# Moving VectorE's SBUF-only work of a fused attention and feed-forward kernel to ScalarE and GpSimd

## The chip, the cores and the metric

One Trainium2 chip, 8 cores. Each core runs the same program on its own 2 of the 16 sequences, with no talk between cores. The time is the device time in microseconds (us) of the slowest core. A core has TensorE (PE: matrix products; its weight loads are shown apart as PEld), VectorE (DVE), ScalarE (ACT), GpSimd (POOL) and SyncE (SP, which issues the DMAs here). The engines run side by side, each through its own list in order, and wait for each other by semaphores. SBUF is the working memory, PSUM the small memory that PE writes its products to; POOL reads and writes SBUF only.

## The reference, cut to what matters

For x of 16 x 1024 x 256, all in f32:

```
xn = (x - mean) / sqrt(var + 1e-5)                       # over the 256 features
q  = up_q(c) + rope(rot_q(c)),  c = xn @ Wd_q + b        # rope: x0*cos - x1*sin, x1*cos + x0*sin
k  = up_k(d) + rope(xn @ Wk_r), d = xn @ Wd_kv + b
v  = d @ Wu_v + b
s  = softmax(q k^T / sqrt(16 + 128 + 128)) v @ Wo + bo   # 16 heads of 16 features
t(u, w) = (u / (rms(u) + 1e-8)) @ ternary(w)^T           # ternary: sign(w) where |w| > half of mean |w|
g  = silu(t(gelu(t(xn, w_up)), w_down))                  # 256 -> 1024 -> 256
out = x + s * g
```

The first ternary layer needs xn divided by its own rms, which is called y below; the second one needs the rms of the 1024 hidden values of each token, which is taken from a sum of their squares.

## The kernel before, in words

The program has two parts. `project` (the part that the change touches) makes q, k, v and the gate g; `attend` then does the scores, the exponentials and the products with v, and writes the output. A third part in higher precision runs only if a limit was passed, and does not run here.

`project` works on blocks of 512 tokens, numbered m = 0 to 3 (two blocks for each of the core's two sequences). Each block has 8 slots, one for each 128-row slice f = 0 to 7 of the 1024 hidden values. The order of every engine is written out by hand in `first_slots` (f = 0 to 3), `second_slots` (f = 4 to 7), `last_slots` and `slots`. In the first four slots of block m, the rest of the attention inputs of block m is made (`with_rest`, `read_values`), block m - 1's products with w_down end (`down`), and the normalised input of block n = m + 1 is transposed (`transpose_xn`, read by `read_xT`). In the last four, block n's compressed inputs (`compress`), angle parts (`with_angles`) and the transposes of y (`transpose_y`) follow. In every slot PE makes a slice (`up`), and then:

- `hidden` (ACT): gelu in place in PSUM, then the square into SBUF, then the upper half-precision part into SBUF, three operations;
- `lower_hidden` (DVE): the rest of the slice, PSUM minus the upper part, which frees the PSUM bank for the slice after next;
- `add_squares` (POOL): adds the square to a running sum `sq_sum`, one chain of 7 additions a block;
- `sum_of_squares` (PE): after the last of them, products of the sum with ones; `mean_square` (DVE) reads the result from PSUM.

The other PSUM results share three banks in turn (`PAIR`): a product that wants a bank waits (`claim`) until the one three places before it in that list has been read. For the two halves of block n's transposed input, in blocks m > 0, these are `with_rest` of the third rest product and `mean_square`.

The factors of the normalisation go over two engines: `statistics` and `variances` (DVE), `roots` (POOL, powers of a half), then `factors`, six DVE operations on 128 x 4 values. `normalise` (ACT, L690) makes xn from x in SBUF by scale and shift; `scale_for_hidden` (DVE, L873) makes y from x in SBUF, four operations of 128 x 256; `upper_part` (ACT) and `lower_part` (DVE, L880) split y into two half-precision parts. `with_angles` takes each angle product from PSUM twice, once times cosine and once times sine. `largest` (DVE) takes the largest absolute value of q and k. `rotate` and `lower_heads` (POOL) finish the rotation and take the lower half-precision part of q and k. `gate_scale` (DVE) and `root_of_mean` (POOL) make the factor of the gates, which `gates` (ACT) apply.

SP stores q and k of each block, and, once blocks 0 and 1 have been stored, loads them for `attend` as 48 transfers (`load_group`) ahead of the stores of block 2 in its queue.

Of the kernel before, what the change touches and what calls it, by code (L numbers as in the profile page):

```python
# [14 lines left out]
F16 = mybir.dt.float16  # L15
# [6 lines left out]
P = 128  # L22
# [182 lines left out]
def build_program(nc, x, pack0, pack1, pack2, buv, wo, bo, wup, wdn, cos, sin, eye16, out):  # L205
# [5 lines left out]
    with ExitStack() as ctx:  # L211
# [17 lines left out]
        with ExitStack() as part1:  # L229
            def sb(name, shape, dt=F32):  # L230
# [15 lines left out]
            for name in ("wdq", "wdkv", "wuq", "wqr", "wuk"):  # L246
# [35 lines left out]
def project(nc, sem, sb, ctx, B, c, v_ones, gate, qk_max, shared, sc, sources, wup, wdn, x, halves_d, full_d):  # L282
# [7 lines left out]
    SQ_RING = 3  # L290
# [21 lines left out]
    ln = {k: sb(f"ln_{k}", [P, NT]) for k in ("rstd", "rms", "rmse", "r", "c2", "shift")}  # L312
    ln |= {k: sb(f"ln_{k}", [P, 2, NT]) for k in ("var", "root")}
# [32 lines left out]
    gelu_done, hhi_ready, sq_ready, sum_step = sem("gelu_done"), sem("hhi_ready"), sem("sq_ready"), sem("sum_step")  # L346
# [127 lines left out]
    def _(pe):  # L474
# [196 lines left out]
    def _(act):  # L671
# [11 lines left out]
        def normalise(n):  # L683

            act.wait_ge(ln_step, LN_STEPS * n + LN_STEPS)
# [40 lines left out]
        def gates(m, function):  # L726
            act.wait_ge(r_ready, m + 1)
# [13 lines left out]
        def hidden(m, f):  # L741
# [4 lines left out]
            if f == 0:  # L746
# [1043 lines left out]
```

## Time and profile before

| what | us |
|---|---|
| median of 3 runs (453.73 to 454.97) | 454.55 |
| the profiled execution | 453.76 |
| its span on the slowest core (8 cores: 449.0 to 451.9) | 451.9 |
| PE busy over the span | 382.7 |
| ACT busy | 334.5 |
| DVE busy | 196.8 |
| POOL busy | 113.2 |

The profiled execution's own time is 1.9 us more than the span, which runs from the first to the last instruction. `project` takes the span from its start to about 181 us; `attend` the rest, with ACT's exponentials (L1540) as its longest work. The profile lists for each engine what it did when, how long it sat idle ahead of an instruction, and which engine's semaphore ended that wait; "issue" stands where it names no releaser. PEclk is the granted clock of TensorE as a share of full speed: 1.0 is 2.4 GHz, 0.5 is 1.2 GHz.

### The profile page before, as it was taken

The page shows a single profiled execution, that of the slowest core. Times are in us where ns is not written, and L with a number is a line of the kernel's source. Part 1 is how long each engine was busy: PE and PEld are TensorE (multiplying, and loading weights), DVE is VectorE, ACT ScalarE, POOL GpSimd, SP SyncE. Part 2 cuts the span into 40 slices and gives each one's busy share as a digit, 9 for nine tenths or more (in the row PEclk, how much of TensorE's full clock was granted, in tenths as well). Part 3 has the DMA queues.
Part 4 walks back from the last instruction along what each step waited for, and adds up shares of the span by engine and source line. Part 5 has one row for each costly group of instructions (what it writes and reads, how often), then busy time and mean ns, then how long its engine had stood idle before and what let it go on. Part 6 is the DMA issues. An engine that isn't in the chain of part 4 may idle for free.

```text
span 451.9 us, 6332 instructions; the slowest of 8 cores (449.0 to 451.9 us)
## 1 busy us (share of the span) xinstructions
PE 382.7 (85%) x2366; PEld 139.8 (31%) x2366; DVE 196.8 (44%) x344; ACT 334.5 (74%) x421; POOL 113.2 (25%) x80
## 2 busy tenths in 40 slices
PE   6894599699699985999888888888889998888890
PEld 5442255455465653211111111111112221111260
DVE  4597986677648663122000006304511220066822
ACT  2447256466375558699999999999998889999700
POOL 4046266556636752000000000080000000006211
PEclk9696599899799999799999999999999999999997
DMA  7744201345800400200300402504200124032002
GB/s 206 172 156 143 89 0 49 139 115 135 198 25 0 159 29 6 48 1 0 51 0 13 107 0 46 166 2 106 84 1 23 43 49 73 1 56 93 16 27 73
DMA packets 24437, 30.50 MB, mean 67 GB/s; under 512 B 5104, under 2 KB 17200, under 8 KB 24400
## 3 DMA queue, kind: packets, MB, share of 16 engines
q1 hardware_dynamic: 24400, 30.04, 25.3%
q8 instruction: 20, 0.33, 0.3%
q14 instruction: 17, 0.14, 0.1%
HBM read 15.50 MB, written 10.55 MB: 58 GB/s over the span
## 4 chain that ended last, share of the span: by engine, by line
ACT 27%; PE 22%; issue 5%; DVE 5%; DVEq 0%
ACT probs L1540 27%; PE sums L1410 12%; PE scores L1444 4%; PE shared L1419 2%; DVE raw L1563 2%; DVE den_s L1585 2%; PE shared L168 1%; PE sums L1450 1%; PE scores L1481 1%; PE scores L1480 0%; DVE o L1588 0%; PE scores L1513 0%; PE sums L1419 0%; DVE den_max L1581 0%; PE scores L1498 0%
## 5 line engine op out<-in xcount | busy, mean ns | idle before, releaser
L1540 ACT ACTIVATE probs<-scores 128x1024 f32<-128x1024 f32 x256 | 236.5, 1150 | 12.9 <-PE scores L1444 12.6
L1410 PE MATMUL sums<-probs,v_ones 128*32 128x512 f32 x1024 | 136.4, 604 | 25.4 <-ACT probs L1540 19.3
L1444 PE MATMUL scores<-stack_q,stack_k 49*128 49x512 f16 x512 | 78.3, 384 | 3.5 <-PEq L229 3.5
L1563 DVE COPY raw<-sums 128x512 f32<-128x512 f32 x16 | 11.1, 691 | 125.5 <-PE sums L1410 125.5
L1716 POOL TENSOR_TENSOR gated_bias<-gate_s,bo_s 128x1024 f32<-128x1024 f32 x4 | 9.5, 2382 | 223.9 <-DMA x_r<-in_x 223.6
L744 ACT ACTIVATE bank<-bank 128x512 f32<-128x512 f32 x32 | 18.8, 586 | 53.9 <-PE bank L503 53.8
L1444 PEld LDWEIGHTS scores<-stack_q,stack_k 49*128 49x128 f16 x512 | 14.7, 94 | 106.4 <-ACT probs L1540 94.4
L1410 PEld LDWEIGHTS sums<-probs,v_ones 128*32 128x32 f32 x1024 | 20.6, 107 | 87.0 <-ACT probs L1540 81.7
L1069 POOL TENSOR_TENSOR sq_sum<-sq_sum,sq 128x512 f32<-128x512 f32 x28 | 35.7, 1276 | 43.6 <-ACT sq L756 43.6
L503 PE MATMUL bank<-yT,wup_t 128*128 128x512 f16 x128 | 35.4, 402 | 1.6 <-DVE h_parts L896 1.6
L567 PE MATMUL bank<-wdn_t,h_parts 128*128 128x256 f16 x256 | 34.5, 282 | 2.0 <-DVE h_parts L896 1.6
L503 PE MATMUL bank<-xT,pack 128*128 128x512 f32 x64 | 33.2, 655 | 1.3 <-DVE xT L885 1.3
L567 PEld LDWEIGHTS bank<-wdn_t,h_parts 128*128 128x128 f16 x256 | 25.6, 101 | 15.7 <-issue 8.6
L1585 DVE RECIPROCAL den_s<-den_s 128x256 f32<-128x256 f32 (+1 forms) x16 | 28.0, 1752 | 0.5
L896 DVE TENSOR_TENSOR h_parts<-bank,h_parts 128x512 f16<-128x512 f32 x32 | 21.9, 686 | 13.6 <-ACT h_parts L760 13.0
L503 PE MATMUL bank<-ct,pack 128*128 128x512 f32 x48 | 24.5, 599 | 1.0 <-DVE rot_q L921 1.0
L487 PE MATMUL bank<-pack,xn 128*128 128x128 f32 x32 | 7.8, 403 | 14.1 <-issue 8.1
L503 PEld LDWEIGHTS bank<-yT,wup_t 128*128 128x128 f16 x128 | 13.0, 104 | 19.7 <-issue 9.9
L760 ACT CAST h_parts<-bank 128x512 f16<-128x512 f32 x32 | 18.5, 579 | 0.0
L690 ACT ACTIVATE xn<-x_s,ln_shift,ln_rstd 128x256 f32<-128x256 f32 x16 | 8.3, 594 | 12.6 <-DVE ln_c L842 12.6
L756 ACT ACTIVATE sq<-bank 128x512 f32<-128x512 f32 x28 | 16.7, 597 | 0.9
L503 PEld LDWEIGHTS bank<-xT,pack 128*128 128x128 f32 x64 | 13.1, 213 | 13.9 <-issue 13.1
(129 smaller groups left out, 375.6 us busy)
## 6 DMA issues: line engine op xcount, KB each, us to landing
stack_q<-q_halves SPq DMA_DIRECT2D x48, 64.0 KB, 2.2
stack_k<-k_halves SPq DMA_DIRECT2D x48, 64.0 KB, 2.2
q_full<-rot_q SPq DMA_DIRECT2D x4, 512.0 KB, 3.7
k_full<-rot_k SPq DMA_DIRECT2D x4, 512.0 KB, 4.0
x_r<-in_x SPq DMA_DIRECT2D x4, 512.0 KB, 4.6
out<-x_r SPq DMA_DIRECT2D x8, 256.0 KB, 2.2
den_s<-raw SPq DMA_DIRECT2D x28, 64.0 KB, 2.3
o<-raw SPq DMA_DIRECT2D x28, 64.0 KB, 2.3
```

The source lines that it names most:

```text
L503: last = nc.tensor.matmul(out, w, m, start=(j == 0), stop=(j == len(pairs) - 1))
L567: last = nc.tensor.matmul(out, h_parts[:, i, f, t * P:(t + 1) * P], c["wdn"][:, f], start=(f == 0 and i == 0 and t % 2 == 0), stop=(f == K ...
L744: nc.scalar.activation(h, h, ACT.Gelu).then_inc(gelu_done, 1)
L756: nc.scalar.activation(sq[:, s % SQ_RING], h, ACT.Square).then_inc(sq_ready, 1)
L760: nc.scalar.copy(h_parts[:, 0, f], h).then_inc(hhi_ready, 1)
L896: nc.vector.tensor_tensor(h_parts[:, 1, f], region("up", m, f), h_parts[:, 0, f], ALU.subtract).then_inc(rd["up"], 1)
L1069: nc.gpsimd.tensor_tensor(total, total, sq[:, ((KF - 1) * m + f - 1) % SQ_RING], ALU.add).then_inc(sum_step, 1)
L1410: last = nc.tensor.matmul(sums[32 * j:32 * j + 32], v_ones[:, b, s % KT, g * GH + j], probs[:, s % 2, j], start=(s % KT == 0), stop=(s % K ...
L1444: mm = nc.tensor.matmul(scores[:, slot(G, s, i), r], sc.stack["k"][rows, g, col, s % KT * P:(s % KT + 1) * P], sc.stack["q"][rows, g, col, ...
L1540: nc.scalar.activation(probs[:, n % 2, 2 * i:2 * i + 2], scores[:, (2 * n + i) % RING], ACT.Exp, scale=SCORE_SCALE).then_inc(exp_done, 1)
L1563: nc.vector.tensor_copy(raw[:, G % 2, half * BT:(half + 1) * BT], sums[:]).then_inc(evacuated, 1)
L1585: nc.vector.reciprocal(den[rows, k, at], den[rows, k, at]).then_inc(rden_ready, 1)
```

## The change

- The factors of the normalisation are made by POOL alone, in a chain of eight small operations (`factors`), and those of the gates too (`gate_scale`, three operations). `variances`, `roots`, `root_of_mean` and the DVE versions go.
- y of blocks 1 to 3 is made by ACT (`scale_for_hidden`), its lower part by POOL (`lower_part`). Block 0 keeps both on DVE.
- xn of block n + 1 is made by ACT at the end of block m's slots, one block ahead of where it stood, except block 1's, which stands behind `upper_heads` in block 0.
- The squares go into two sums: slices 0 and 1 start them, POOL adds the even ones (3 a block), DVE the odd ones (3 a block), and PE multiplies both with ones (8 products instead of 4). Blocks 1 and 3 keep their sums in the gate's space of block 3.
- `with_angles` is one operation of 2 x 512 on the angle product, which is read as if it stood there twice.
- In DVE's list `mean_square` goes ahead of the fourth `with_rest`, and `largest` and `round_weights` to other places.

```diff
         def sum_of_squares(m):
-            pe.wait_ge(sum_step, (KF - 1) * (m + 1))
+            for parity in range(2):
+                pe.wait_ge(added[parity], ADDS * (m + 1))
             out = claim("ss", m, 0)
             for at in range(NT):
...
+                for parity in range(2):
+                    last = nc.tensor.matmul(out[:, at:at + 1], sq_sum[m % 2][:, parity, at * P:(at + 1) * P],
+                                            c["ones"][:, 0:1], start=(parity == 0), stop=(parity == 1))
...
+        def scale_for_hidden(n):
+            act.wait_ge(ylo_ready, n)
+            for t in range(NT):
+                last = nc.scalar.activation(y[:, t], x_s[:, n % 2, t], ACT.Identity, scale=ln["scale"][:, 0, t:t + 1],
+                                            bias=ln["shift"][:, 0, t:t + 1])
+            last.then_inc(y_ready, 1)
...
             if m == 0:
                 sum_sizes(1, "wdn")
-            if following:
-                normalise(n)
+            elif following:
+                scale_for_hidden(n)
             hidden(m, 1)
             upper_heads(m, 0)
+            if m == 0:
+                normalise(1)
...
             hidden(m, 3)
+            if m == 0:
+                scale_for_hidden(1)
...
             hidden(m, 7)
+            if n + 1 < N:
+                normalise(n + 1)
...
                                     ).then_inc(rd["up"], 1)
+            if f > 1 and f % 2:
+                k = ADDS * m + f // 2 - 1
+                dve.wait_ge(sq_ready, KF * m + f + 1)
+                if k:
+                    dve.wait_ge(added[1], k)
+                total = sq_sum[m % 2][:, 1]
+                nc.vector.tensor_tensor(total, total, sq[:, 1, k % 2], ALU.add).then_inc(added[1], 1)
...
-            nc.vector.scalar_tensor_tensor(rot[name][:, 2 * e], ps, bias, c["cos" if e == 0 else "sin"][:, tokens],
-                                           ALU.add, ALU.mult)
-            nc.vector.scalar_tensor_tensor(rot[name][:, 2 * e + 1], ps, bias, c["sin" if e == 0 else "cos"][:, tokens],
-                                           ALU.add, ALU.mult).then_inc(rd["qk"], 1)
+            nc.vector.scalar_tensor_tensor(rot[name][:, 2 * e:2 * e + 2], ps.unsqueeze(1).broadcast_to([P, 2, BT]), bias,
+                                           c["angles"][:, :, tokens], ALU.add, ALU.mult).then_inc(rd["qk"], 1)
...
             lower_hidden(m, 1)
+            if m:
+                mean_square(m - 1)
             with_rest(m, 7)
-            if n < N:
-                scale_for_hidden(n)
...
-            largest(m, 0)
-            if m:
-                mean_square(m - 1)
             if n < N:
                 read_xT(n, 0)
             lower_hidden(m, 2)
             if n < N:
                 read_xT(n, 1)
+            if m == 0:
+                round_weights(1, "wdn")
+            largest(m, 0)
...
+        def factors(n):
...
+            nc.gpsimd.tensor_tensor(ln["var"][:], mv[:, :, 1].unsqueeze(1).broadcast_to([P, 2, NT]), c["ln_eps"][:],
+                                    ALU.add).then_inc(ln_step, 1)
+            pool.wait_ge(ln_step, at + 1)
+            nc.gpsimd.tensor_tensor(ln["scale"][:], ln["var"][:], c["halfs"][:], ALU.pow).then_inc(ln_step, 1)
+            nc.gpsimd.tensor_tensor(ln["less"][:], mean, c["minus"][:], ALU.mult).then_inc(ln_step, 1)
+            pool.wait_ge(ln_step, at + 3)
+            nc.gpsimd.tensor_tensor(ln["rms"][:], ln["scale"][:, 0], ln["scale"][:, 1], ALU.mult).then_inc(ln_step, 1)
+            pool.wait_ge(ln_step, at + 4)
+            nc.gpsimd.tensor_tensor(ln["rmse"][:], ln["rms"][:], c["rms_eps"][:], ALU.add).then_inc(ln_step, 1)
+            pool.wait_ge(ln_step, at + 5)
+            nc.gpsimd.tensor_tensor(ln["r"][:], ln["rmse"][:], c["minus"][:], ALU.pow).then_inc(ln_step, 1)
+            pool.wait_ge(ln_step, at + 6)
+            nc.gpsimd.tensor_tensor(ln["scale"][:, 0], ln["scale"][:, 1], ln["r"][:], ALU.mult).then_inc(ln_step, 1)
+            pool.wait_ge(ln_step, at + 7)
+            nc.gpsimd.tensor_tensor(ln["shift"][:], ln["less"][:].unsqueeze(1).broadcast_to([P, 2, NT]),
+                                    ln["scale"][:], ALU.mult).then_inc(ln_step, 1)
+
+        def lower_part(n):
+            pool.wait_ge(yhi_ready, n + 1)
+            nc.gpsimd.tensor_tensor(y_parts[:, 1], y[:], y_parts[:, 0], ALU.subtract).then_inc(ylo_ready, 1)
...
             rotate(m, 1)
-            add_squares(m, 1)
-            lower_heads(m, 0)
+            if m == 0:
+                factors(1)
             add_squares(m, 2)
             if m:
-                root_of_mean(m - 1)
+                gate_scale(m - 1)
+            lower_heads(m, 0)
             lower_heads(m, 1)
-            add_squares(m, 3)
             add_squares(m, 4)
+            if following:
+                lower_part(n)
             if n + 1 < N:
-                roots(n + 1)
+                factors(n + 1)
```

How the lists of two engines move, at the places that the prediction speaks of. First DVE in the first half of block 1, before: `h_parts` is `lower_hidden`, `ms_mean` is `mean_square`, `xT` is `read_xT`, `qk_max` is `largest`, `rot_k` from a bank and `rot_k` is `with_rest`.

```order
L921 SCALAR_TENSOR_TENSOR rot_k<-bank,pack,rot_k 128x512 [waits rope_ready,qk_in_psum]
L896 TENSOR_TENSOR h_parts<-bank,h_parts 128x512 [waits hhi_ready]
L921 SCALAR_TENSOR_TENSOR rot_k<-bank,pack,rot_k 128x512 [waits rope_ready,qk_in_psum]
L873 TENSOR_SCALAR y<-x_s,mean_var,ln_c 128x256 [waits ylo_ready,ln_step]
L873 TENSOR_SCALAR y<-x_s,mean_var,ln_c 128x256 x3
L928 TENSOR_REDUCE qk_max<-rot_q 128x1 [waits qk_read]
L944 TENSOR_SCALAR ms_mean<-bank 128x4 [waits ss_in_psum]
L885 COPY xT<-bank 128x512 [waits xT_in_psum]
```

The same place after:

```order
L923 SCALAR_TENSOR_TENSOR rot_k<-bank,pack,rot_k 128x512 [waits rope_ready,qk_in_psum]
L893 TENSOR_TENSOR h_parts<-bank,h_parts 128x512 [waits hhi_ready]
L946 TENSOR_SCALAR ms_mean<-bank 128x4 [waits ss_in_psum]
L923 SCALAR_TENSOR_TENSOR rot_k<-bank,pack,rot_k 128x512 [waits rope_ready,qk_in_psum]
L882 COPY xT<-bank 128x512 [waits xT_in_psum]
```

The four operations on y are gone from between, `largest` stands behind the reads, and `mean_square` comes one `with_rest` earlier.

Then POOL in block 0, before, from the rotation of k on: `rot_k` is `rotate`, `ln_root` is `roots`, `sq_sum` is `add_squares`, `low_q` and `low_k` are `lower_heads`.

```order
L1061 TENSOR_TENSOR ln_root<-ln_var,halfs 128x8 [waits var_ready]
L1077 TENSOR_TENSOR rot_k<-rot_k 128x512 [waits qk_read]
L1078 TENSOR_TENSOR rot_k<-rot_k 128x512
L1069 TENSOR_TENSOR sq_sum<-sq_sum,sq 128x512 [waits sq_ready]
L1092 TENSOR_TENSOR low_q<-rot_q,q_rows 128x1024 [waits high_ready]
```

The same place after:

```order
L1081 TENSOR_TENSOR rot_k<-rot_k 128x512 [waits qk_read]
L1082 TENSOR_TENSOR rot_k<-rot_k 128x512
L1045 TENSOR_TENSOR ln_var<-mean_var,ln_eps 128x8 [waits xn_ready,y_ready,mv_done]
L1048 TENSOR_TENSOR ln_scale<-ln_var,halfs 128x8 [waits ln_step]
L1049 TENSOR_TENSOR ln_less<-mean_var,minus_one 128x4
L1051 TENSOR_TENSOR ln_rms<-ln_scale 128x4 [waits ln_step]
L1053 TENSOR_TENSOR ln_rmse<-ln_rms,rms_eps 128x4 [waits ln_step]
L1055 TENSOR_TENSOR ln_r<-ln_rmse,minus_one 128x4 [waits ln_step]
L1057 TENSOR_TENSOR ln_scale<-ln_scale,ln_r 128x4 [waits ln_step]
L1059 TENSOR_TENSOR ln_shift<-ln_less,ln_scale 128x8 [waits ln_step]
L1074 TENSOR_TENSOR sq_sum<-sq_sum,sq 128x512 [waits sq_ready]
L1104 TENSOR_TENSOR low_q<-rot_q,q_rows 128x1024 [waits high_ready]
```

The one power operation ahead of the rotation has become the whole chain of factors behind it, each step but one waiting for the step ahead of it.

## Rows read from the trace of the kernel before

**Rows 1.** Busy time by stretch (start:end, length, engines' busy us, PEclk, DMA, GB/s)

```profile
26.40:70.99 44.59, 32.29 (x127) 16.95 (x126) 38.91 (x70) 22.16 (x36) 25.11 (x18) 0.81 0.20 67
70.99:107.19 36.20, 32.16 (x165) 19.64 (x164) 26.19 (x54) 21.61 (x38) 21.93 (x16) 0.95 0.39 115
83.90:87.20 3.30, 3.30 (x16) 2.77 (x17) 1.65 (x3) 0.00 (x0) 3.05 (x2) 0.51 0.42 139
107.19:144.10 36.91, 32.87 (x166) 19.89 (x165) 24.03 (x41) 21.61 (x38) 20.30 (x15) 0.91 0.38 89
120.00:125.00 5.00, 4.94 (x20) 3.58 (x21) 1.89 (x3) 0.00 (x0) 3.12 (x2) 0.51 0.92 212
```

**Rows 2.** PE's waits up to 190 us (total us, times, longest)

```profile
PE bank L503 <- DVE xT L885: 8.4, 2, 7.2
PE bank L487 <- issue: 8.1, 2, 4.0
```

**Rows 3.** Timeline of block 1 (start us, us, engine, operation, [idle before])

```profile
77.04 0.95 PE L577 MATMUL bank<-ones_s,sq_sum 128*128 128x1 f32 x8
...
79.66 2.90 DVE L873 TENSOR_SCALAR y<-x_s,mean_var,ln_c 128x256 f32<-128x256 f32 x4
...
82.48 1.21 DVE L928 TENSOR_REDUCE qk_max<-rot_q 128x1 f32<-128x1024 f32 x1
...
83.61 0.15 DVE L944 TENSOR_SCALAR ms_mean<-bank 128x4 f32<-128x4 f32 x1
...
83.86 1.87 PE L487 MATMUL bank<-pack,xn 128*128 128x128 f32 x8 [4.04 <-issue]
```

**Rows 4.** Timeline of block 0

```profile
36.52 2.07 PE L487 MATMUL bank<-pack,xn 128*128 128x128 f32 x8 [2.51 <-DVE rot_k L921]
...
40.46 2.12 POOL L1092 TENSOR_TENSOR low_q<-rot_q,q_rows 128x1024 f16<-128x1024 f32 x1 [0.16 <-ACT q_rows L724]
...
40.73 6.66 DVE L873 TENSOR_SCALAR y<-x_s,mean_var,ln_c 128x256 f32<-128x256 f32 x4
...
50.63 2.08 PE L503 MATMUL bank<-pack,ct 128*128 128x256 f32 x4 [7.16 <-DVE xT L885]
...
59.73 1.03 PE L503 MATMUL bank<-yT,wup_t 128*128 128x512 f16 x4
```

**Rows 5.** Instructions that write y and its parts (ns min/median/max)

```profile
L880 DVE TENSOR_TENSOR y_parts<-y,y_parts x4: 1214/1221/2287, 15.1 to 128.6; 128x1024 f16<-128x1024 f32 x4
```

**Rows 6.** POOL's groups by shape up to 181 us (count, busy us, mean ns)

```profile
L1092 POOL TENSOR_TENSOR low_k<-rot_k,high_k 128x1024 f16<-128x1024 f32 x4 | 8.5, 2136 | 0.0
...
L1061 POOL TENSOR_TENSOR ln_root<-ln_var,halfs 128x8 f32<-128x8 f32 x4 | 6.6, 1652 | 10.7 <-DVE ln_var L826 10.7
...
L1083 POOL TENSOR_TENSOR ms_rms<-ms_mean,halfs 128x4 f32<-128x4 f32 x4 | 4.1, 1018 | 4.9 <-DVE ms_mean L944 4.9
...
L1126 POOL MEMSET halfs<- 128x8 f32 x1 | 0.1, 104 | 0.3 <-POOLq L1779 0.3
```

**Rows 7.** Timeline of POOL in `attend`: two operations that depend on each other

```profile
297.11 2.36 POOL L1720 TENSOR_TENSOR x_r<-x_r,gated_bias 128x1024 f32<-128x1024 f32 x1 [0.18 <-POOL gated_bias L1716]
```

**Rows 8.** Timeline of ACT at the start

```profile
10.12 2.08 ACT L690 ACTIVATE xn<-x_s,ln_shift,ln_rstd 128x256 f32<-128x256 f32 x4 [7.88 <-DVE ln_c L842]
```

**Rows 9.** DVE's and ACT's groups by shape up to 181 us

```profile
L910 DVE SCALAR_TENSOR_TENSOR rot_k<-bank,pack,cos_s 128x512 f32<-128x512 f32 x4 | 3.0, 749 | 3.9 <-PE bank L503 3.9
...
L863 DVE SCALAR_TENSOR_TENSOR wdn_t<-gate_s,limit 128x2048 f16<-128x2048 f32 x1 | 2.3, 2340 | 0.0
...
L756 ACT ACTIVATE sq<-bank 128x512 f32<-128x512 f32 x28 | 16.7, 597 | 0.9
```

**Rows 10.** Timeline of the end of `project`

```profile
175.75 0.16 DVE L944 TENSOR_SCALAR ms_mean<-bank 128x4 f32<-128x4 f32 x1 [1.93 <-PE bank L577]
...
177.46 1.57 ACT L733 ACTIVATE gate_s<-bank,ms_r 128x256 f32<-128x256 f32 x4
```

**Rows 11.** Timeline of SP in block 2

```profile
116.49 0.88 SPq L424 DMA_DIRECT2D k_full<-rot_k  x1
```

More of the change, by code:

```diff
@@ L311, in project @@
     mv = sb("mean_var", [P, NT, 2])
-    ln = {k: sb(f"ln_{k}", [P, NT]) for k in ("rstd", "rms", "rmse", "r", "c2", "shift")}
-    ln |= {k: sb(f"ln_{k}", [P, 2, NT]) for k in ("var", "root")}
+    ln = {k: sb(f"ln_{k}", [P, NT]) for k in ("rms", "rmse", "r", "less")}
+    ln |= {k: sb(f"ln_{k}", [P, 2, NT]) for k in ("var", "scale", "shift")}
     xn = sb("xn", [P, NT, D])
@@ L683, in normalise @@
         def normalise(n):
[L685 removed]
+            act.wait_ge(ln_step, LN_STEPS * (n + 1))
             if n:
@@ L945, in mean_square @@
                                     ).then_inc(rd["ss"], 1)
-        def gate_scale(m):
-            dve.wait_ge(rms_ready, m + 1)
-            nc.vector.tensor_scalar(ms["rmse"][:], ms["rms"][:], RMS_EPS, None, ALU.add).then_inc(rmse_ready, 1)
-            dve.wait_ge(rmse_ready, m + 1)
-            if m:
-                dve.wait_ge(rd["down"], NT * m)
-            nc.vector.reciprocal(ms["r"][:], ms["rmse"][:]).then_inc(r_ready, 1)
         def first_slots(m):
@@ L984, in first_slots @@
                 read_xT(n, 1)
+            if m == 0:
+                round_weights(1, "wdn")
+            largest(m, 0)
             read_values(m, 0)
             lower_hidden(m, 3)
-            if m:
-                gate_scale(m - 1)
             read_values(m, 1)
-            if m == 0:
-                round_weights(1, "wdn")
         def second_slots(m):
             n = m + 1
-            lower_part(n)
             lower_hidden(m, 4)
@@ L1004, in second_slots @@
             with_angles(n, 1)
-            largest(m, 1)
             lower_hidden(m, 6)
             read_second_yT(n)
+            largest(m, 1)
             with_angles(n, 2)
             lower_hidden(m, 7)
-            if n + 1 < N:
-                factors(n + 1)
             with_angles(n, 3)
@@ L1025, in last_slots @@
             mean_square(m)
-            gate_scale(m)
         nc.vector.memset(c["ones"][:], 1.0).then_inc(filled, 1)
@@ L1034, in _ @@
                                 ).then_inc(blocks_read, 1)
-        factors(0)
-        scale_for_hidden(0)
+        scale_first_block()
         for k in range(KD):
             read_xT(0, k)
-        lower_part(0)
+        lower_part_of_first_block()
         limits_of(0)
```

142 lines of the change are left out of this document (66 added, 76 removed).

## The prediction

> **What bounds the kernel now.** I read the windows first. The attention part (`attend`) is not touched by the change, so the question is what `project` (0 to 181 us) waits for. There PE should be the limit: in block 1, 36.20 us long, PE is busy 32.16, in block 2 32.87 of 36.91, but in block 0 only 32.29 of 44.59 [rows 1]. So the second view is PE's list of waits: 7.2 us once for the read of a transposed input, and twice 4.0 with no releaser named [rows 2]. The third is the timeline around both.
>
> The 4.04 in block 1 ends at 83.86. What ended at that moment is `mean_square` on DVE, 83.61 to 83.76, which frees the bank of the second transposed half; it stood behind y (79.66, 2.90) and `largest` (1.21) [rows 3]. Block 2 has the same order and the same wait [rows 2]. Behind each wait PE runs at the lower of its two clock levels for a while: PEclk is 0.51 over 3.3 us in block 1 and over 5.0 us, of which 4.94 busy, in block 2 [rows 1].
>
> The 7.16 in block 0 has another cause. There the four operations on y take 6.66 us, from 40.73, while POOL runs without a pause from 40.46 [rows 4]; in block 1 they take 2.90 with POOL less busy [rows 3]. DVE's operation with two SBUF inputs shows the same: the lower part of y takes 1.21 us, and 2.29 the one time that POOL is at work [rows 5]. So a DVE operation whose operands are all in SBUF waits here until POOL's current instruction ends, and y got one operation in for each POOL instruction.
>
> **The change part by part**, against the profiled execution's own 453.76 us (1.9 more than its span; the median of the runs is 0.8 higher).
>
> *POOL's chain of factors.* Eight operations: a power of 128x8, 1.65, one of 128x4, 1.02 [rows 6], and six additions or products of 128x4 or 128x8, which the trace does not show. Six steps wait for the step ahead, 0.18 each [rows 7]. A small operation is at least the 0.10 of a MEMSET of that size; at most, taking the powers' fixed part, 1.02 - (1.65 - 1.02) = 0.39, rounded up to 0.4 [rows 6]. I take 0.2, nearer the memset, since a power has more to set up. The chain is 1.65 + 1.02 + 1.08 + 6 x 0.2 = 5.0 us (4.35 to 6.2).
>
> *Start.* The old chain, from the statistics (ready about 7.1) to ACT's xn at 10.12 [rows 8], is 3.0 us. The new one ends 5.0 after 7.1, so all that follows starts 2.0 later (1.3 to 3.2): **+2.0**. No other work hides this; PE waits for xn.
>
> *Block 0.* xn of block 1 needs the chain behind `rotate`. I walk it with the 2.0 in: the merged angle operations end at 30.6, `rotate` on k near 33.3, the chain would end at 38.3, and DVE's `negative_weights` (one SBUF input where `round_weights` has two, taken at about half of its 2.34, 1.3 [rows 9]) gets in once and holds the chain up: 39.6. ACT then starts xn, and PE its transposes at about 40.3, where before it was 36.52 [rows 4]. From there to the sixth slice it was 23.2 us (59.73 - 36.52). Now: transposes 2.1 at the lower clock (42.4); ACT, behind xn (2.08, [rows 8], to 41.7), needs three operations of 0.6 [rows 9], 43.5; `lower_hidden` and the second read, 0.7 each as any 512-element read of PSUM [rows 9], 44.8; `round_weights`, two SBUF inputs, waits for the end of POOL's 2.12 on q (44.3 to 46.4), then takes 2.34 [rows 9], 48.8; `largest` 1.21 [rows 3], the value read 0.75, 50.7. That frees the bank for `compress`, 1.7; `down` 0.9; the sixth slice starts at 53.4. So 59.73 - 53.4 = 6.3 gained with the start's 2.0 already paid: **-8.3** for the block. Without the lock on `round_weights` it is 1.6 more; with small operations of 0.4, 1.2 less twice, here and at the start.
>
> *Blocks 1 and 2.* y is off DVE, `mean_square` follows PE's sum at once, and xn of the next block is ready a whole half-block earlier, so both 4.04 waits go. The clock's loss goes with them: 3.3 x 0.49 = 1.6 and 5.0 x 0.49 = 2.4 [rows 1]. PE pays for the second sum: 4 products took 0.8 from start to next start (0.95 busy, [rows 3]), 4 more take **0.8**. Block 1: -4.04 - 1.6 + 0.8 = **-4.8**; block 2: -4.04 - 2.4 + 0.8 = **-5.6**.
>
> What comes late next? PE itself: 31.3 us a block. POOL: of its 21.9 us in block 1 [rows 1] four additions go (512 elements, half of `low_k`'s 2.14 and a little, 1.2 each) and the two powers (1.65 and 1.02); the factors (5.0), `gate_scale` (2.6) and the lower part of y (2.14, as `low_k`) come [rows 6]. That is 24.2 of 31.3 us, but nearly without a pause from slice 2 of a block to the next block's rotation. By my walk the lower part of y ends about 1.3 us ahead of PE's `transpose_y`, the rotation 2 us ahead of its use. ACT gets 2.08 more a block, at 21.6 busy of 36 [rows 1]: hidden by its idle time. The merged angle operation of 1024 costs half of 2.34 to 1.3, against two of 0.75 issued 0.66 apart [rows 9]: 0.1 gained on DVE, nothing on the path. DVE's 12 odd additions cost some 0.65 each (half of 1.21, [rows 5]) and stand ahead of `read_values` and `with_angles`, whose consumers have 2 us or more; cost 0, or up to 1 us a block if each waits for a whole POOL instruction.
>
> On that wait the trace shows 1.07 us extra, once (2.29 - 1.21, [rows 5]). The Trainium skill (SBUF — State Buffer, section Who interferes with whom) states that a VectorE instruction with two SBUF inputs is shut out by a GpSimd instruction that reads SBUF for all of that instruction. By it each odd addition can wait up to 2.14 us, by the row 1.07; 12 of them are 26 or 13 us of DVE time, in neither case on the path as walked, and the trace agrees with the rule in the one case it has.
>
> *Block 3 and the end.* In block 3 the factor of the gates comes at the same time as before within 0.1: its 2.6 us chain on POOL replaces one that DVE's operations waited in: **+0.1**. At the end there is no cover: +0.8 for the sum, and from `mean_square` (175.75) to the gates (177.46, [rows 10]) 1.7 us become 1.02 + 0.18 + 0.2 + 0.18 + 1.02 + 0.1 = 2.7: **+1.8**.
>
> *The sum*: +2.0 - 8.3 - 4.8 - 5.6 + 0.1 + 1.8 = -14.8; 453.8 - 14.8 = 439.0 for an execution like the profiled one, 0.8 more for the median: **439.7**. Its own range by the bounds is 436 to 443.
>
> **The rivals.** *POOL becomes the bound.* The small operations take 0.4, each odd addition holds POOL up by its 0.65, and the 1.3 us of slack of y's lower part is gone; `transpose_y` then waits 1 to 2 us a block in blocks 1 and 2, with some us at the lower clock behind it. Also SP: its 48 loads go only once POOL's last `lower_heads` of block 1 is stored, and k of block 2 follows them, at 116.49 before [rows 11]. I get 114.6 and a landing near 118.6, while `with_angles` of block 3 wants it at 118.5. Price: 1.2 + 1.2 + 2 x 2 + 0.5 = 7, so 446.5. For it: POOL's dense list. Against it: the slacks above, small but positive.
> The Trainium skill (GPSIMD Engine Reference, section Engine selection) advises against GpSimd for elementwise work, as about twice as slow with two inputs. The trace has 2.14 against 1.21 for such a shape. By the rule this rival is the likely one; by the slacks it is not.
>
> *Slower.* One mechanism: a small operation on POOL is not 0.2 but what the shortest arithmetic in the trace costs, 1.02 [rows 6], or more. At 1.0 the chain is 9.8, POOL's list 30 of 31 us. Price: 4.8 more at the start, 4.8 in block 0, some 2.5 in each of blocks 1 and 2, 0.8 at the end, 2 of lower clock: 17, so 457. It decides from about 0.9 on. Against it: the power's cost grows with its elements (1.02 to 1.65 for twice as many), so most of it is not fixed cost.
>
> *The unnamed wait is not `mean_square`'s.* Then blocks 1 and 2 keep their 4.04 and the lower clock and pay 0.8 each: 439.7 + 12.1 = 452. Against it: the 0.1 us between the end of `mean_square` and PE's start.
>
> *Nothing gained*: PE runs denser and waits elsewhere by as much, 454.
>
> **How the numbers follow.** Forecast 0.62, POOL bound 0.20, unnamed wait 0.06, nothing 0.05, slower 0.07. The range 435 to 448 holds the forecast with its bounds and the first rival, and leaves out the other three, 0.18. A measurement of this kernel tells 0.3%, 1.4 us, from no change; faster by more is 0.62 + 0.20 + 0.06 = 0.88, the same 0.05, slower 0.07.
>
> **What would show it.** In the changed profile: xn of block 0 near 12.1; PE's list of waits without the 7.2 and without the two 4.0; a wait of about 5 for xn in block 0; first slices of blocks 1, 2 and 3 about 31.3 us apart, at PEclk 0.99 or more; POOL's small operations near 0.2; the gates' factor 2.7 after `mean_square`. I am wrong if PE waits for the lower part of y, for `with_rest` behind `rotate`, or for ACT behind xn in blocks 1 and 2, or if the small operations are 0.5 or more.

## The result and the profile after

The changed kernel takes 438.67 us (median of 4, 437.96 to 439.00) beside 454.25 (median of 4, 453.73 to 454.97): a ratio of 0.9661, with an interval of 0.9642 to 0.968. The forecast was 439.7. The profiled execution takes 439.0, its span on the slowest core 437.1 (before 453.76 and 451.9). Times and ratios below leave out executions in which some cores ran for long at a lower granted clock, some 13 to 33 us longer: none of the changed kernel's 4, but one each of e3, e4, e6 and e9, 3 of 5 of e2, 2 of 4 of e7, 3 of 6 of e8 and of e10, and 5 of 8 of e11, whose median over all is 446.5 and whose column below takes six cores, as its profile is of such an execution.

Where the time went, as means over the eight cores of the profiled execution (a block is counted from its first slice to the next block's, the end to the first product of scores; e1, e8 and e11 are experiments below):

| stage, us | before | forecast | after | e1 | e8 | e11 |
|---|---|---|---|---|---|---|
| start, to block 0's first slice | 25.6 | +2.0 | 27.4 | 25.9 | 25.8 | 25.5 |
| block 0 | 44.2 | -8.3 | 35.0 | 43.8 | 31.8 | 30.3 |
| block 1 | 36.3 | -4.8 | 31.2 | 30.8 | 31.2 | 30.3 |
| block 2 | 36.7 | -5.6 | 32.1 | 30.8 | 31.2 | 30.3 |
| block 3 and end | 36.9 | +1.9 | 38.9 | 36.9 | 38.4 | 35.9 |
| `attend` | 270.7 | 0 | 270.2 | 269.8 | 269.7 | 270.0 |
| sum | 450.4 | -14.8 | 434.8 | 437.9 | 428.0 | 422.4 |

The busy time by stretch of the slowest core (core 6; start, block 0, 1, 2, then block 3 with the end), which answers to [rows 1]; the columns are length, then PE, PEld, DVE, ACT and POOL busy, PEclk, DMA share, GB/s:

```profile
0.00:28.20 28.20, 20.66 (x83) 12.95 (x84) 13.39 (x26) 8.78 (x12) 7.94 (x20) 0.82 0.79 212
28.20:64.20 36.00, 29.89 (x127) 15.75 (x126) 29.85 (x49) 25.88 (x44) 29.29 (x29) 0.91 0.28 75
64.20:95.40 31.20, 31.20 (x173) 19.43 (x172) 23.97 (x38) 23.44 (x42) 21.98 (x22) 1.00 0.33 99
95.40:128.70 33.30, 31.72 (x174) 19.30 (x173) 23.47 (x30) 21.48 (x38) 19.64 (x15) 1.00 0.52 130
128.70:167.30 38.60, 33.65 (x201) 20.94 (x199) 21.43 (x36) 23.89 (x41) 16.66 (x14) 0.96 0.17 57
```

Block 1 is now PE alone: 31.20 busy of 31.20, clock 1.00. Block 0 has 6.1 of 36.0 idle, block 2 1.6. PE's waits, beside [rows 2] (total, times, longest):

```profile
PE bank L490 <- ACT xn L695: 9.0, 2, 5.2
...
PE bank L506 <- DVE v_ones L939: 2.1, 1, 2.1
...
PE bank L506 <- DVE rot_q L914: 1.6, 1, 1.6
PE bank L506 <- DVE xT L882: 1.3, 1, 1.3
```

The 7.2 and the two unnamed 4.0 are gone. What is left is xn (5.2 at the start, where it was 3.4 before, and 3.75 in block 0), `read_values` in block 0 (2.1) and the angles in block 2 (1.6); the 1.3 for a transposed input is at the start. Block 1, the place of [rows 3] (the sum's products, `mean_square`, the transposes):

```profile
70.29 1.84 PE L582 MATMUL bank<-ones_s,sq_sum 128*128 128x1 f32 x16
...
72.17 0.16 DVE L946 TENSOR_SCALAR ms_mean<-bank 128x4 f32<-128x4 f32 x1 [0.91 <-PE bank L582]
...
73.80 1.04 PE L490 MATMUL bank<-pack,xn 128*128 128x128 f32 x8
```

`mean_square` follows the products at once, and the transposes start 1.5 us behind it without a wait and at full clock (1.04 for 8, in [rows 3] 1.87).

Block 0, the place of [rows 4]:

```profile
38.68 2.08 PE L490 MATMUL bank<-pack,xn 128*128 128x128 f32 x8 [3.75 <-ACT xn L695]
...
42.43 2.12 POOL L1104 TENSOR_TENSOR low_q<-rot_q,q_rows 128x1024 f16<-128x1024 f32 x1
42.84 3.87 DVE L863 SCALAR_TENSOR_TENSOR wdn_t<-gate_s,limit 128x2048 f16<-128x2048 f32 x1
...
44.52 4.17 POOL L1104 TENSOR_TENSOR low_k<-rot_k,high_k 128x1024 f16<-128x1024 f32 x1
...
48.64 3.63 PE L506 MATMUL bank<-xT,pack 128*128 128x512 f32 x4 [2.14 <-DVE v_ones L939]
...
52.98 1.03 PE L506 MATMUL bank<-yT,wup_t 128*128 128x512 f16 x4
```

`round_weights` (wdn_t) waits for POOL's `low_q` to end and takes 3.87 (2.34 in [rows 9]); then POOL's `low_k` waits for it, 4.17 (2.14 in [rows 6]). The lock works in both directions.

POOL's new chain at the start, beside [rows 6 to 8]:

```profile
6.97 0.20 POOL L1045 TENSOR_TENSOR ln_var<-mean_var,ln_eps 128x8 f32<-128x8 f32 x1 [2.52 <-DVE mean_var L842]
7.25 1.65 POOL L1048 TENSOR_TENSOR ln_scale<-ln_var,halfs 128x8 f32<-128x8 f32 x1
8.87 0.20 POOL L1049 TENSOR_TENSOR ln_less<-mean_var,minus_one 128x4 f32<-128x4 f32 x1
9.15 0.20 POOL L1051 TENSOR_TENSOR ln_rms<-ln_scale 128x4 f32<-128x4 f32 x1
...
11.09 0.20 POOL L1059 TENSOR_TENSOR ln_shift<-ln_less,ln_scale 128x8 f32<-128x8 f32 x1
11.32 2.08 ACT L695 ACTIVATE xn<-x_s,ln_shift,ln_scale 128x256 f32<-128x256 f32 x4 [9.08 <-POOL ln_shift L1059]
```

A small operation takes 0.20, and the next one starts 0.08 behind its end. The end of `project`, beside [rows 10]:

```profile
161.16 0.16 DVE L946 TENSOR_SCALAR ms_mean<-bank 128x4 f32<-128x4 f32 x1 [2.23 <-PE bank L582]
161.40 1.02 POOL L1088 TENSOR_TENSOR ms_rms<-ms_mean,halfs 128x4 f32<-128x4 f32 x1 [6.39 <-DVE ms_mean L946]
...
163.82 1.57 ACT L746 ACTIVATE gate_s<-bank,ms_r 128x256 f32<-128x256 f32 x4 [1.86 <-POOL ms_r L1095]
```

And block 2, beside [rows 11]: the store of k, DVE's angles, PE behind them.

```profile
112.94 0.88 SPq L427 DMA_DIRECT2D k_full<-rot_k  x1
...
119.71 1.28 DVE L914 SCALAR_TENSOR_TENSOR rot_q<-bank,pack,angles 128x1024 f32<-128x1024 f32 x1 [5.47 <-DMA k_full<-rot_k]
...
124.26 1.98 PE L506 MATMUL bank<-xT,pack 128*128 128x512 f32 x4 [1.58 <-DVE rot_q L914]
```

k is issued 3.5 earlier than in [rows 11], while block 2 starts 11.8 earlier (95.4 instead of 107.2). It lands 6.8 us after its issue, and DVE stands still for 5.47 (about 3.2 of that also where k is early, in e6 and e8 below). Cores 4 to 6 lose time by it (block 2 33.2 to 33.7 long), the others hardly (31.2 to 31.7).

### The profile page after: what moved, and what is told of

It is laid out like the page before. It is cut to its first block, busy times and chain, and to the rows that moved or that the text cites. A ratio compares the mean times of both kernels' runs of the same rounds, so it can differ in the third digit from the quotient of the medians.

```text
span 437.1 us, 6375 instructions; the slowest of 8 cores (432.0 to 437.1 us)
## 1 busy us (share of the span) xinstructions
PE 380.5 (87%) x2398; PEld 139.7 (32%) x2398; DVE 185.0 (42%) x285; ACT 339.9 (78%) x433; POOL 117.0 (27%) x108
## 4 chain that ended last, share of the span: by engine, by line
ACT 27%; PE 23%; DVE 5%; issue 5%; DVEq 0%
ACT probs L1557 27%; PE sums L1427 13%; PE scores L1461 4%; PE shared L1436 2%; DVE raw L1580 2%; DVE den_s L1602 2%; PE shared L168 1%; PE sums L1467 1%; PE scores L1498 1%; PE scores L1497 1%; DVE o L1605 0%; PE scores L1530 0%; PE sums L1436 0%; DVE den_max L1598 0%; PE scores L1515 0%
## 5 line engine op out<-in xcount | busy, mean ns | idle before, releaser
L1557 ACT ACTIVATE probs<-scores 128x1024 f32<-128x1024 f32 x256 | 236.5, 1153 | 12.1 <-PE scores L1461 11.8
L757 ACT ACTIVATE bank<-bank 128x512 f32<-128x512 f32 x32 | 18.8, 587 | 36.3 <-PE bank L506 36.2
L506 PE MATMUL bank<-xT,pack 128*128 128x512 f32 x64 | 34.5, 674 | 5.0 <-DVE v_ones L939 2.1
L570 PE MATMUL bank<-wdn_t,h_parts 128*128 128x256 f16 x256 | 32.7, 273 | 1.6 <-DVE h_parts L893 1.6
L506 PE MATMUL bank<-yT,wup_t 128*128 128x512 f16 x128 | 33.5, 385 | 0.0
L506 PEld LDWEIGHTS bank<-yT,wup_t 128*128 128x128 f16 x128 | 12.6, 100 | 16.8 <-issue 8.5
L695 ACT ACTIVATE xn<-x_s,ln_shift,ln_scale 128x256 f32<-128x256 f32 x16 | 8.3, 594 | 11.7 <-POOL ln_shift L1059 11.7
L1650 DVE TENSOR_TENSOR gated<-shared,gate_s 128x256 f32<-128x256 f32 x10 | 4.2, 424 | 27.0 <-PE shared L1436 27.0
L175 DVE TENSOR_REDUCE maxima<-shared 128x16 f32<-128x512 f32 x8 | 5.5, 693 | 23.5 <-PE shared L168 23.5
L772 ACT ACTIVATE sq<-bank 128x512 f32<-128x512 f32 x24 | 14.3, 597 | 0.8
```

Source lines behind the costliest of these rows:

```text
L506: last = nc.tensor.matmul(out, w, m, start=(j == 0), stop=(j == len(pairs) - 1))
L570: last = nc.tensor.matmul(out, h_parts[:, i, f, t * P:(t + 1) * P], c["wdn"][:, f], start=(f == 0 and i == 0 and t % 2 == 0), stop=(f == K ...
L757: nc.scalar.activation(h, h, ACT.Gelu).then_inc(gelu_done, 1)
L772: nc.scalar.activation(sq[:, f % 2, k % 2], h, ACT.Square).then_inc(sq_ready, 1)
L1557: nc.scalar.activation(probs[:, n % 2, 2 * i:2 * i + 2], scores[:, (2 * n + i) % RING], ACT.Exp, scale=SCORE_SCALE).then_inc(exp_done, 1)
```

## The experiments

**e1: the kernel before, `mean_square` moved alone.**

```diff
             lower_hidden(m, 1)
+            if m:
+                mean_square(m - 1)
             with_rest(m, 7)
...
             largest(m, 0)
-            if m:
-                mean_square(m - 1)
```

> The kernel before, with mean_square alone moved to where the change has it (ahead of the fourth with_rest), y still on DVE. Theory: the two unnamed PE waits of 4.0 us in blocks 1 and 2 are waits for mean_square, which stands behind y and largest; both go, with the lower clock behind them (1.6 and 2.4): 12.0 less than 454.25, so 442 (441 to 446, if a part comes back as a wait for the transposed input's read, which is still behind y). Block 0 is unchanged, 44.2 from its first slice to block 1's. Rival: the wait is for something else (POOL, a transfer): 454 and both waits stay at 4.0.

Measured: 441.46, ratio 0.9738 (0.9705 to 0.9771). Blocks 1 and 2 of core 2, and the place of the old wait in block 1:

```profile
69.20:100.00 30.80, 30.62 (x166) 18.54 (x165) 25.91 (x54) 21.51 (x38) 21.39 (x16) 1.00 0.41 114
100.00:130.70 30.70, 30.52 (x165) 18.52 (x164) 24.11 (x42) 21.51 (x38) 20.83 (x16) 1.00 0.54 128
```

```profile
76.27 0.16 DVE L944 TENSOR_SCALAR ms_mean<-bank 128x4 f32<-128x4 f32 x1
77.24 0.75 DVE L921 SCALAR_TENSOR_TENSOR rot_k<-bank,pack,rot_k 128x512 f32<-128x512 f32 x1 [0.81 <-PE bank L503]
...
77.90 1.04 PE L487 MATMUL bank<-pack,xn 128*128 128x128 f32 x8
77.90 2.91 DVE L873 TENSOR_SCALAR y<-x_s,mean_var,ln_c 128x256 f32<-128x256 f32 x4
```

The unnamed wait was `mean_square`. y still takes its 2.91 on DVE, but behind PE's start, and costs nothing there. This one moved operation gives 12.5 us (the kernel before took 453.98 beside it); the whole change gives 15.6.

**e2: the kernel before, y of blocks 1 to 3 on ACT alone.**

```diff
+            nc.vector.tensor_tensor(ln["shift2"][:], ln["shift"][:], ln["r"][:], ALU.mult).then_inc(ln_step, 1)
...
             if following:
                 normalise(n)
+                scale_on_act(n)
...
-            if n < N:
-                scale_for_hidden(n)
```

> The kernel before, with y of blocks 1 to 3 made by ACT right behind xn, one more small product on DVE for its shift, everything else in its old place (mean_square stays behind largest). Theory (DVE's SBUF-only operation waits for POOL's current instruction): block 0 loses y's 6.66 us from DVE's list, PE's wait of 7.2 for the transposed input falls below 2 and the block is 5 to 6.5 shorter; in blocks 1 and 2 the wait of 4.0 falls by y's 2.9 to about 1.1, with 0 to 2 of clock each; 454.25 - 5.7 - 5.8 - 2 = 441 (439 to 444). Rival (no lock; y costs only its four undisturbed operations, 4 x 0.35 = 1.4 a block): 454.25 - 3 x 1.4 = 450.

Measured: 442.53 and 444.17 (two executions, no interval). Block 0 is 39.4 (-4.8), blocks 1 and 2 are 33.5 and 34.3. On core 0 (total, times, longest):

```profile
PE bank L487 <- issue: 4.2, 2, 2.1
...
PE bank L503 <- DVE xT L895: 1.6, 1, 1.6
```

The lock's theory holds in block 0 (7.2 to 1.6). In blocks 1 and 2 the wait fell by 1.9, not by 2.9: on ACT y now stands ahead of the gelu of slice 1, and DVE, which has `with_rest` and `largest` behind that slice, waits for it:

```profile
69.08 2.08 ACT L697 ACTIVATE y<-x_s,ln_shift,ln_c 128x256 f32<-128x256 f32 x4
...
72.77 0.69 DVE L906 TENSOR_TENSOR h_parts<-bank,h_parts 128x512 f16<-128x512 f32 x1 [2.17 <-ACT h_parts L768]
```

**e3: the kernel before, POOL's lower parts of block 0 in four pieces each.**

```diff
+            pieces = 4 if n == 0 else 1
+            for i in range(pieces):
+                at = slice(i * BT // pieces, (i + 1) * BT // pieces)
+                last = nc.gpsimd.tensor_tensor(low[name][:, :, at], full[name][:, :, at], upper[:, :, at], ALU.subtract)
```

> The kernel before, with POOL's two lower_heads of block 0 cut into four pieces each of 128 x 2 x 128 (the same work in shorter instructions), DVE's list untouched. Theory (the lock lasts for one POOL instruction, and DVE gets in between two): pieces of about 0.55 us let y's four operations in after 0.35 + 0.55 each, so y of block 0 takes 3.6 instead of 6.66 and PE's 7.2 wait is about 3 shorter: 451 (450 to 452). Rival (DVE and POOL share the memory's bandwidth, whatever the length of an instruction): y stays at 6.7, 454 to 455.

Measured: 449.95, ratio 0.9912 (0.988 to 0.9945). Core 3, block 0:

```profile
39.83 2.69 POOL L1096 TENSOR_TENSOR low_q<-rot_q,q_rows 128x256 f16<-128x256 f32 x4 [0.15 <-ACT q_rows L724]
40.11 2.57 DVE L873 TENSOR_SCALAR y<-x_s,mean_var,ln_c 128x256 f32<-128x256 f32 x4
...
46.66 2.07 PE L503 MATMUL bank<-pack,ct 128*128 128x256 f32 x4 [3.67 <-DVE xT L885]
```

POOL does the same work, 0.6 longer, and DVE's y falls from 6.66 to 2.57, PE's wait from 7.16 to 3.67 (on all eight cores y takes 6.7 before and 2.6 here). So DVE waits by instructions of POOL, not for a share of a bandwidth: shown. The Trainium skill (SBUF — State Buffer, section Who interferes with whom) says that between a GpSimd instruction and a VectorE instruction in a two-port mode, such as a scaling in SBUF, the one that comes first holds the shared ports for its whole duration; the trace agrees, by these 6.66 and 2.57.

**e4: the changed kernel, `mean_square` back behind `with_rest` and `largest`.**

```diff
-            if m:
-                mean_square(m - 1)
             with_rest(m, 7)
+            if m:
+                largest(m, 0)
+                mean_square(m - 1)
```

> The changed kernel, with mean_square of blocks 1 to 3 back behind the fourth with_rest and largest. Theory (its place sets PE's wait for the bank): PE waits about largest's 1.2 us again, ahead of the transposes in blocks 1 and 2, with up to 1.6 of clock behind each: 441 to 442 (440 to 443). Rival (once y is off DVE its place does not matter): 438.7 within 0.3%.

Measured: 441.46, ratio 0.9732 (0.9691 to 0.9774); blocks 1 and 2 are 32.6 and 32.7 long, 1.4 to 1.5 more than PE's 31.2. PE's wait is back:

```profile
PE bank L490 <- issue: 2.4, 2, 1.2
```

**e5: the changed kernel, odd additions on POOL.**

```diff
-                nc.vector.tensor_tensor(total, total, sq[:, 1, k % 2], ALU.add).then_inc(added[1], 1)
...
+            add_squares(m, 3)
             add_squares(m, 4)
```

> The changed kernel, with the three odd additions a block back on POOL (second sum kept, its add of slice 3 ahead of y's lower part). Theory (POOL's list is nearly full, DVE's additions cost nothing on the path): three additions of 1.2 us on POOL make y's lower part 1.2 later, which had 1.3 to spare, and the next rotation 2.4 later, which had 2; PE waits 0 to 2 us a block in blocks 0 to 2 and 0.5 more at the end: 441 (439 to 444). Rival (DVE's additions hold POOL up and wait for it, so that they cost more than they save): 437 to 438.

Measured: 437.40, ratio 0.965 (0.9627 to 0.9673): not told apart from the changed kernel's, and not slower. Block 1 of core 1, with POOL busy 24.31 (22.49 on that core of the changed kernel):

```profile
62.50:93.70 31.20, 31.20 (x174) 19.42 (x173) 20.62 (x34) 23.46 (x42) 24.31 (x24) 1.00 0.33 97
```

My theory fell: POOL had the room. Moving these additions to DVE was free, and brought nothing.

**e6: the changed kernel, SP's stores of block 2 between the second and third group of loads.**

```diff
         for g in range(NG):
+            if g == NG // 2:
+                stores(2)
             sc.load_group(sp, 0, g)
-        stores(2)
         stores(3)
```

> The changed kernel, with SP's stores of block 2 between the second and the third of the four groups of loads instead of behind all four. Theory (k_full of block 2 is late because it is queued behind the loads, and on some cores DVE's angles of block 3 and PE behind them wait for it): k_full is issued at about 105 instead of 112.9, DVE's wait of 5.5 us goes, block 2 is 31.2 to 31.6 long on all cores (before this edit 33.3 to 33.7 on cores 4 to 6): 437.2 (436.4 to 438). Rival (the later loads only meet the stores of block 3, or the wait had cover): 438.7 within 0.3%.

Measured: 438.56, ratio 0.966 (0.964 to 0.968). k goes out at 105.67 on the slowest core, and block 2 is 31.2 on all eight: the mechanism is as expected. The time is not. The mean core gains 0.7 (433.6 instead of 434.3 over the executions), but the time is that of the slowest core, and in the profiled execution that was one whose block 0 had taken 36.1 instead of 34.4.

**e7: the changed kernel, xn's shift right behind the first power.**

```diff
-            act.wait_ge(ln_step, LN_STEPS * (n + 1))
+            act.wait_ge(ln_step, LN_STEPS * n + XN_STEPS)
...
+            nc.gpsimd.tensor_tensor(ln["shift"][:, 1], ln["less"][:], ln["scale"][:, 1], ALU.mult).then_inc(ln_step, 1)
             nc.gpsimd.tensor_tensor(ln["rms"][:], ln["scale"][:, 0], ln["scale"][:, 1], ALU.mult).then_inc(ln_step, 1)
```

> The changed kernel, with POOL's chain reordered: the shift of xn comes right behind the first power, and ACT's xn waits for four steps, not for all eight; one product of 0.2 more. Theory (start and block 0 wait for the chain's end): xn comes 1.0 + 4 x 0.2 + hops = 2.0 us sooner at the start and in block 0, where PE's wait of 3.75 for xn falls to about 1.8: 438.7 - 4.0 = 434.7 (434 to 436). Rival (in block 0 the wait moves to round_weights behind POOL's operation, which decides in any case): only the start's 2.0, 436.7.

Measured: 433.32 and 436.29 (two executions, no interval). The start is 26.0 (-1.4), block 0 32.0 (-3.0), and block 2 33.5 (+1.4): k is still behind the loads, and its store takes 6.1 to 8.3 us to land on the eight cores (4.7 to 7.7 in the changed kernel). Core 6:

```profile
107.43 0.99 SPq L428 DMA_DIRECT2D k_full<-rot_k  x1
...
115.21 1.28 DVE L916 SCALAR_TENSOR_TENSOR rot_q<-bank,pack,angles 128x1024 f32<-128x1024 f32 x1 [7.58 <-DMA k_full<-rot_k]
```

**e8: e6 and e7 together, and the last gate factor's addition and reciprocal on DVE.**

```diff
+            dve.wait_ge(ms_step, at + 1)
+            nc.vector.tensor_scalar(ms["rmse"][:], ms["rms"][:], RMS_EPS, None, ALU.add).then_inc(ms_step, 1)
...
+            nc.vector.reciprocal(ms["r"][:], ms["rmse"][:]).then_inc(ms_step, 1)
```

> The changed kernel with three edits together: SP's order, the shift of xn early, and of the last gate factor the addition and the reciprocal on DVE instead of POOL (0.3 instead of 1.3). Theory, each with its own term: -1.4 - 4.0 - 1.0 = 432.3 (431.5 to 434). Rival (block 0's gain is taken back by round_weights): 434.5. If none of the three is on the path: 438.7.

Measured: 432.06, ratio 0.9533 (0.9508 to 0.9559), below the changed kernel's interval. With SP's order block 2 is 31.2 on all cores again, and k lands 4.6 to 5.2 us after its issue: on the mean core e6's edit takes 0.9 off block 2 by itself and 2.3 behind e7.

**e9: the edits of e1 and e2 together, nothing else.** (The diff is those two.)

> The kernel before with the edits of e1 and e2 alone: mean_square ahead of the fourth with_rest, and y of blocks 1 to 3 on ACT behind xn; factors, squares, angles, gate factor and lower part of y as before. Theory (these two carry the gain, the rest of the change only adds cost at the start and the end): block 0 is 5.3 shorter as in e2, blocks 1 and 2 are 30.7 each as in e1, start, block 3 and end as before: 453.7 - 5.3 - 5.6 - 6.0 = 436.8 (435.5 to 438.5), at or under the changed kernel's 438.7. Rival (the whole chain on POOL and the earlier xn are needed for block 0 as well as for blocks 1 and 2): 441 or more.

Measured: 439.44, ratio 0.9671 (0.9629 to 0.9713), 1 above my range; not told apart from the changed kernel. Seven cores have the stages as expected (block 0 38.9). One has a block 0 of 41.4: PE's waits there are those of the others, but the granted clock is at its lower level for 17.1 us in one piece, where the others have 6.8 to 10.2; and the slowest core is the time. So the rest of the change sums to about nothing: beside e9 it gains 4.2 more in block 0 and gives that back at the start (+1.6), in blocks 1 and 2 (+1.5) and in block 3 with the end (+1.9). Which of the remaining moves gives the 4.2 no run separates. In block 0 of e9 (core 0) PE still waits 3.8 for `lower_hidden`, which comes behind xn and y on ACT, and 2.6 for `with_rest`, which comes behind the factors on DVE.

**e10: e8 with `round_weights` behind the first `read_values`.**

```diff
             read_values(m, 0)
+            if m == 0:
+                round_weights(1, "wdn")
             lower_hidden(m, 3)
```

> e8 with DVE's round_weights of block 0 behind the first read_values instead of ahead of it, and largest at the end of that half block. Theory (PE's last wait of 3.0 in block 0 is for that read, which stands behind 3.87 of round_weights and 1.2 of largest): the wait goes, block 0 falls from 31.8 to about 29.8: 432.1 - 2 = 430 (429 to 431.5). Rival (ACT, with y in front of its next slice, is as late): 432.

Measured: 431.71, ratio 0.9498 (0.9467 to 0.9529); the interval overlaps that of e8. The wait for v_ones fell from 3.0 to 0.5, but block 0 only from 31.8 to 31.3: PE waits 1.2 there for xn on every core, on four of them the lower clock follows for 3.4 us and the block is 31.9, on the other four it does not and the block is 30.7. Inconclusive in time.

**e11: e10 with one sum of squares, all seven additions on POOL.**

```diff
-                for parity in range(2):
-                    last = nc.tensor.matmul(out[:, at:at + 1], sq_sum[m % 2][:, parity, at * P:(at + 1) * P],
-                                            c["ones"][:, 0:1], start=(parity == 0), stop=(parity == 1))
+                last = nc.tensor.matmul(out[:, at:at + 1], sq_sum[m % 2][:, 0, at * P:(at + 1) * P],
+                                        c["ones"][:, 0:1], start=True, stop=True)
```

> e10 with one sum of squares instead of two: all seven additions a block on POOL, none on DVE, 4 products with ones on PE instead of 8. Theory (the second sum costs PE 0.45 a block and 0.9 at the end, and DVE's additions save nothing): -3 x 0.45 - 0.9 = -2.2 against e10, so about 428 (427 to 430). Rival (POOL, with 3 to 4 more additions of 1.27 a block, becomes the bound and y's lower part is late): 430 to 433.

Measured: 426.08 (median of three executions), ratio 0.9397 (0.9372 to 0.9422): faster than either kernel, 12.6 below the changed one. Blocks 0 to 2 of core 4:

```profile
25.50:55.90 30.40, 28.91 (x128) 15.73 (x127) 26.53 (x46) 25.77 (x44) 29.02 (x32) 0.94 0.40 114
55.90:86.20 30.30, 30.30 (x166) 18.53 (x165) 20.24 (x34) 23.45 (x42) 27.90 (x28) 1.00 0.34 103
86.20:116.50 30.30, 30.30 (x166) 18.53 (x165) 18.83 (x26) 21.48 (x38) 27.67 (x22) 1.00 0.51 136
```

In blocks 1 and 2 POOL is busy up to 27.9 of 30.3, and PE still waits for nothing. The second sum cost 0.9 a block, and more at the end. There, the sum's products and what follows them on PE, core 0 of e10, then of e11:

```profile
148.40 2.41 PE L584 MATMUL bank<-ones_s,gate_s 128*128 128x1 f32 x16
150.67 3.57 PE L652 MATMUL shared<-wup_t 128*128 128x512 f16 x8
```

```profile
146.58 0.95 PE L582 MATMUL bank<-ones_s,gate_s 128*128 128x1 f32 x8
147.39 1.89 PE L650 MATMUL shared<-wup_t 128*128 128x512 f16 x8
```

2.3 from start to next start against 0.8: the granted clock of e10's core 0 fell at 149.5, 1.1 us into the sixteen one-column matmuls, and stayed low for 10.2 us. In both kernels PE had waited 1.6 us for `lower_hidden` just before. The clock fell while the sixteen ran on seven of e10's eight cores, and on three of the changed kernel's; while eight ran it fell on no core of e11 or of the kernel before (on one of e11 0.1 us behind them).

**e12: the changed kernel, angles in two operations.**

```diff
+            nc.vector.scalar_tensor_tensor(rot[name][:, 2 * e], ps, bias, c["angles"][:, 0, tokens], ALU.add, ALU.mult)
+            nc.vector.scalar_tensor_tensor(rot[name][:, 2 * e + 1], ps, bias, c["angles"][:, 1, tokens],
+                                           ALU.add, ALU.mult).then_inc(rd["qk"], 1)
```

> The changed kernel with the angles taken in two operations of 512 again instead of one of 2 x 512. Theory (0.1 us of DVE per angle product, off the path): 438.5 within 0.3%. Rival (DVE is on the path in block 0, where the last angle operation comes ahead of everything): 0.2 to 0.5 more; above 440 it would have mattered.

Measured: 439.31, ratio 0.9679 (0.9657 to 0.9702). No difference in time that this tells from the changed kernel's. In the trace the rival's condition holds: block 0 is 34.9 on all eight cores, 0.5 more than the 34.4 of five cores of the changed kernel, and PE waits 0.7 instead of 0.2 for the rotated q there. So the merged operation is on the path in block 0, for half a microsecond; no core of e12 has the block of 36.0.

## Why the prediction came out, step by step

The time was 1.0 us below the forecast. The reasons held, some sizes did not, and that the sum came so near is in part luck: the mean core gained 0.9 more than forecast in block 0, 0.3 more in block 1 and 0.5 in `attend`, and 1.0 less in block 2. Of the steps:

- *What bounds.* Shown by e1 for the unnamed waits and by e3 for the lock on y. The prediction named three reasons why the two 4.0 waits would go; e1 shows that the first place of `mean_square` is enough, and that y's leaving DVE was not needed for it.
- *POOL's chain*, 5.0: measured 4.3 (6.97 to 11.29). The small operation, 0.2, was right; the mis-sized term is the hop between dependent steps, 0.18 from [rows 7], in truth 0.08.
- *Start*, +2.0: +1.8, near by luck. From the statistics to xn it takes 4.5 us on every core instead of 3.1, so the chain costs 1.4. The other 0.4 was not forecast: the statistics end 0.2 later, and on four cores the lower clock lasted 10.2 us at the start instead of 6.8.
- *Block 0*, -8.3: -9.2. On core 6 the order was as walked. The transposes came 1.6 early, at 38.68 (40.3 forecast), and PE waited 3.75 for xn instead of about 5: the chain was 0.6 shorter, and `negative_weights` held it up for 0.6 and not 1.3. `round_weights` came behind `low_q` as said, but the sixth slice started at 52.98 (53.4), since behind the wait for v_ones PE had the lower clock for 3.4 us, which the walk did not have. So on this core two misses offset each other. The block has two lengths, 34.4 on five cores and 36.0 on three, which have this second stretch at the lower clock. Which one a core gets, I cannot say; that stays open, and e6 missed by it.
- *Block 1*, -4.8: -5.1.
- *Block 2*, -5.6: -4.6. The step that failed is k's store. The forecast priced it at 0.5 inside a rival (issue 114.6, landing 118.6, wanted at 118.5). Its 4.0 to land is the median over the four blocks' stores; that of block 2, behind the loads, had taken 7.3 in the kernel before, where it had cover. In the changed kernel it was issued at 112.94, took 6.8, and cost 2.0 to 2.5 on three cores. e6, e7 and e8 show that it is SP's order.
- *The second sum*, 0.8: 0.9 (e10 against e11). The forecast paid for it in blocks 1 and 2 and at the end, but block 3 has one too, that of block 2's squares.
- *Block 3 up to its own sum*, +0.1: -0.1 on all cores, by luck. The sum left out costs 0.9 there, and as much went that was not forecast: PE's short waits in the middle of the block fell from 1.1 to 0.2.
- *From the last sum's first product to the scores*, +1.8: on five cores 8.1 instead of 6.2, as forecast. The gate factor's chain was 2.66 (2.7 forecast). On the three cores where the granted clock fell during the sixteen products it is 0.5 to 1.1 more, which was not in the sum.
- *The odd additions and the merged angles at nothing*: the additions as forecast (e5); the angles are worth 0.5 in block 0 (e12), too little to show in the time.
- *The first rival, POOL the bound*, had its chance from slacks of 1.3 and 2 us that I walked. The real ones are larger: e5 and e11 put 1.8 and 5.4 more busy us on POOL in block 1 than the same cores of the changed kernel have, and PE did not wait there.

## What to carry to other kernels

A wait without a named releaser can be settled by what ended at that very moment on another engine; here one small operation, moved ahead of long ones that nobody waited for, gave 12.5 us, where the whole change gives 15.6. An operation moved to another engine should be priced with what it adds at the ends of the program, where no other work covers it, and once for every place where it runs: all of this change beyond the two moves of e9 earned and spent about the same. And where every core must be done, look at the slowest core: a gain on the mean core (e6) can leave the time where it was.

## What was not expected of the hardware

- The lock between DVE and POOL alternates at the ends of instructions and holds up both: `round_weights` 3.87 for 2.34, and the `low_k` behind it 4.17 for 2.14. Shorter POOL instructions shorten DVE's wait (y from 6.66 to 2.57).
- Dependent POOL operations of 128x4 follow each other after 0.08 us, where two large ones had 0.18.
- The 512 KB store of block 2's k, queued behind 48 loads of 64 KB, took 4.7 to 7.7 us to land in the changed kernel; block 1's took 3.0 to 3.9, and with half of the loads behind it (e8) block 2's took 4.6 to 5.2.
- The granted clock fell while sixteen one-column matmuls ran at the end of `project` on seven of eight cores in e10 and on three of eight in the changed kernel; while eight of them ran, behind the same wait of 1.6 us, on no core of e11 or of the kernel before.
